# Moving the layer norms of a self-attention stage and of its router inside a two-layer perceiver block

## The diff under test

At the entrance, the statistics of batches 0 to 2 are no longer issued ahead of the last output projection of the cross-attention, but each just before the rows that use it; those of batch 3 are issued after the projection pieces of batch 0. The first step of `route(b)` is no longer issued at the end of batch b but, in batch b + 1, behind the exponentials and before a `fill()`; all later steps move down by one place. In batch 0 one `fill()` is taken out behind the exponentials, so its piece is issued by a later call.

```diff
@@ -1254,7 +1254,6 @@
-        t_rate = [norm_rate(b) for b in range(3)]
         while waiting:
             project_out(300)
@@ -1456,7 +1455,6 @@
             if b > 0:
                 fill()
-            route_step()
             need("pe", *tq, *tk)
@@ -1487,10 +1485,9 @@
             for h in range(16):
                 t = tick("act", act.activation(T2[:, h, :], T2[:, h, :], ACT.Exp, bias=M2[:, 1, h:h + 1], scale=0.125,
                                                accum_out=M2[:, 2, h:h + 1]))
+            route_step()
             fill()
             route_step()
-            if b == 0:
-                fill()
             tp, t_avb = turn(lambda j: P2[:, j:j + 4, :], lambda j: T2[:, j, :], 16, t, None, ["act", "dve"])
@@ -1539,16 +1536,14 @@
             routing[0] = route(b)
-            route_step()
-
-        t_n = [norm_rows(b, t_rate[b]) for b in range(2)] + [None] * 2
-        t_yt[0] = norm_turn(0, t_n[0], 6)
-        t_rate.append(norm_rate(3))
+
+        t_yt[0] = layernorm(0, 6)
+        t_n = [None] + [norm_rows(1, norm_rate(1))] + [None] * 2
         rest(project(0, 0))
         t_yt[1] = norm_turn(1, t_n[1], 7)
-        for b in range(2, 4):
-            t_n[b] = norm_rows(b, t_rate[b])
+        t_n[2] = norm_rows(2, norm_rate(2))
         rest(project(0, 1))
+        t_n[3] = norm_rows(3, norm_rate(3))
         t_yt[2] = norm_turn(2, t_n[2], 6)
         t_yt[3] = norm_turn(3, t_n[3], 7)
```

## The program it belongs to

```python
x = x + xattn(layernorm(x), ctx, ctx, mask, ...)   # L1_xattn, 16 heads, 2048 keys
x = x + attn(layernorm(x), wq, wk, wv, wo)         # L1_attn, 16 heads of 64, causal, rotary
x = x + ffn(layernorm(x), gate_w, w1, w2, w3)      # L1_ffn: softmax gate, top 2 of 8 experts

def _layernorm(x, eps=1e-05):
    m, v = mean(x), var(x)
    return (x - m) / sqrt(v + eps)
```

## The kernel as it stood

| | before |
|---|---|
| median of 3 runs | 1886.25 us (1884.95 to 1889.63) |
| profiled execution | 1884.95 us, span 1883.3 us |
| busy share of the span | PE 93%, PEld 76%, DVE 62%, ACT 52%, POOL 13% |
| mean granted TensorE clock | 0.97 |
| first scaling of the self-attention stage (L142) | 1307.44 us |
| residual adds of its batches 0 to 3 (L1523) | 1369.7 to 1502.7 us |
| L136 square root | 24 times, 0.20 us each, with 8 table loads of 1.28 us |
| L1488 exponentials | 64 times, 0.39 us each, with 4 table loads |

### Its profile

How to read it: one execution, slowest core, us unless ns; L and a number is a source line. 1 busy time by engine, 2 the same in 40 slices (tenths; PEclk the granted TensorE clock), 3 DMA queues, 4 the chain that set the end, 5 groups by cost and what they waited for, 6 DMA issues and landing times. The chain is left out here.

```text
span 1883.3 us, 25719 instructions
## 1 busy us (share of the span) xinstructions
PE 1751.3 (93%) x9446; PEld 1434.6 (76%) x9446; DVE 1170.5 (62%) x2453; ACT 983.6 (52%) x2033; POOL 240.8 (13%) x138
## 2 busy tenths in 40 slices
PE   6999999989898999999999999998999769889996
PEld 4788888867787789999899898885555457678785
DVE  4777777754634246667677677997444366676653
ACT  5666767642343235556566566885322355565552
POOL 0000000000000022112112211221211021221221
PEclk8999999999999999999999999998999879999998
DMA  6222222117501598878677676675300356775721
GB/s 237 89 101 90 93 87 101 68 56 285 168 1 36 196 291 274 239 230 246 192 237 228 207 223 199 183 224 217 126 6 7 145 181 220 250 274 197 261 63 58
DMA packets 147131, 310.01 MB, mean 165 GB/s; under 512 B 11472, under 2 KB 100816, under 8 KB 135440
## 3 DMA queue, kind: packets, MB, share of 16 engines
q1 hardware_dynamic: 145072, 301.85, 49.1%
q0 software_dynamic: 1920, 6.36, 1.0%
HBM read 226.88 MB, written 81.28 MB: 164 GB/s over the span
## 5 line engine op out<-in xcount | busy, mean ns | idle before, releaser
L1120 ACT CAST PTH<-bank 128x512 fp32r<-128x512 f32 x256 | 149.8, 585 | 164.7 <-PE bank L1115 164.7
L1122 DVE TENSOR_TENSOR PTL<-bank,PTH 128x512 fp32r<-128x512 f32 x256 | 175.9, 687 | 95.0 <-ACT PTH L1120 94.0
L1647 DVE TENSOR_TENSOR WS<-EW,WS 128x1024 fp32r<-128x1024 f32 (+1 forms) x120 | 150.4, 1263 | 72.0 <-ACT WS L1644 71.7
L1100 ACT ACTIVATE TT<-TT,MX 128x512 f32<-128x512 f32 x256 | 186.5, 729 | 8.6 <-DVE MX L1090 8.6
L1072 DVE CUSTOM_DVE_ANT_0 TT<-bank,MASK 128x512 f32<-128x512 f32 x256 | 173.9, 681 | 5.9 <-POOL MASK L1053 5.3
L1644 ACT CAST WS<-EW 128x1024 fp32r<-128x1024 f32 (+1 forms) x144 | 139.4, 977 | 50.1 <-PE bank L1664 45.8
L1115 PE MATMUL bank<-IDN,TT 128*128 128x128 f32 x1024 | 155.2, 274 | 4.0 <-DVE RS L1165 2.9
L101 PE MATMUL bank<-BCH,WKT 128*128 128x256 f32 x512 | 150.3, 294 | 5.5 <-DVE BCL L629 4.7
L102 PE MATMUL bank<-BCL,WKT 128*128 128x256 f32 x512 | 146.7, 287 | 0.0
L103 PE MATMUL bank<-BCH,WKT 128*128 128x256 f32 x512 | 146.7, 286 | 0.0
L1141 PE MATMUL bank<-PTH,VG 128*128 128x256 f32 x512 | 142.6, 300 | 0.2 <-DVE PTL L1122 0.2
(11 more groups left out here) (292 smaller groups left out, 4366.1 us busy)
## 6 DMA issues: line engine op xcount, KB each, us to landing
EW<-in_ewg SPq DMA_DIRECT2D x48, 1024.0 KB, 5.6
KST<-tmp_k SPq DMA_DIRECT2D x43, 768.0 KB, 5.7
tmp_k<-EKH SPq DMA_DIRECT2D x128, 256.0 KB, 2.8
EW<-in_ewg SPq DMA_DIRECT2D x24, 768.0 KB, 5.0
CT<-in_ctxT SPq DMA_DIRECT2D x32, 512.0 KB, 3.2
CN<-in_ctxN SPq DMA_DIRECT2D x32, 512.0 KB, 3.2
BCT<-in_ctxT SPq DMA_DIRECT2D x32, 512.0 KB, 3.5
tmp_k<-EKL SPq DMA_DIRECT2D x64, 256.0 KB, 2.8
```

What stands on the lines that cost most here:

```text
L1100: t_e[(n, kc)] = tick("act", act.activation(TT[:, sl, cs], TT[:, sl, cs], ACT.Exp, bias=MX[:, n % 4, 5:6], scale=SC1, accum_out=SUM[:, b % ...
L1120: t = tick("act", act.copy(PTH[:, q], bank[bk][:]))
L1122: t = free[bk] = tick("dve", dve.tensor_tensor(PTL[:, q], bank[bk][:], f(PTH[:, q]), ALU.subtract))
L1647: t_lo = tick(low, E[low].tensor_tensor(WS[:, s, 1, 0:n * w], src, f(WS[:, s, 0, 0:n * w]), ALU.subtract))
```

## A guess before measuring

The prediction took one chain of TensorE and ScalarE turns in causal self-attention as the bound. Terms -0.7 + 3.2 + 1.3 - 8 + 11.2 gave +7 us, with 1 to 2 us of clock about 8: 1894.5 us, range 1888 to 1900.

## Measured

Slower: a run takes 0.56% more time than it did.

Seven runs of the kernel after took 1899.25 us in the median (1895.25 to 1901.78), beside 1889.63 us (1884.95 to 1891.52) for the kernel before. The ratio of the means of these runs is 1.0056 (that of the medians 1.0051), 95% interval 1.0046 to 1.0067: slower by 0.56%, which on 1886.25 us is 10.6 us and gives 1896.8 us. The profiled execution took 1898.16 us, its span is 1896.5 us, its mean granted clock 0.966. TensorE still has 9446 products and is busy for 1756.4 us.

The account below looks back on a forecast made before the run.

Parts of the forecast that it names:

- The starts of batches 1 to 3, 8 us gained: Start of batches 1 to 3: query copy about 1.4 us earlier, norm transposes off the way to the scores; 8 us gained together.
- Behind the exponentials, 2.9 us each until the probabilities are turned: Batches 1 to 3, behind the last exponential: table load, root, reciprocal and scaling, transposes delay turning the probabilities; 2.9 us lost each.
- The table load, 1.28 us each: Batches 1 to 3, behind the last exponential: loading the square root's table costs 1.28 us, part of the 2.9 us lost each.
- The gate products, 1.0 us each, now in front of the values: Batches 1 to 3: eight passes that filled idle time before now delay the values, about 1.0 us.
- The lower clock, 1 to 2 us: TensorE: longer idle stretches hold its granted clock at the lower level somewhat longer, 1 to 2 us lost.
- The entrance, 0.7 us gained and 3.2 lost: Entrance: statistics leaving VectorE ahead of the last residual add gain 0.7 us; batch 3's, queued behind rotary products, cost 3.2 us.
- Batch 0 without its third projection piece behind the exponentials, 1.3 us: Batch 0: losing the piece that covered the exponentials gives about 2.3 us idle against some 1 us hidden later; +1.3 us.
- The way to a faster kernel, a table load hidden in ScalarE's waiting: ScalarE loads the table while still waiting, gate products stay hidden, shorter batch starts leave 1883 us; over 0.3% faster, chance 0.05.

## Looking back

### Why the prediction had the direction and came out short

The measured outcome is 10.6 us slower, ratio 1.0056; the forecast was 8.25 us slower, at 1894.5 us. The main cause is that the router's square root is issued on ScalarE behind the sixteen exponentials of each batch, while the norm's transposes, which need its result, stand on TensorE ahead of those of the probabilities. TensorE idled 5.75 us there in batch 1, where it had idled 1.31. With only the router's steps moved the kernel took 1.0067 times the time before (1.0046 to 1.0088, four runs); with the same steps, but the first one issued ahead of the scores, 0.9998 times (0.9989 to 1.0007, twelve runs). That is 0.69%, about 13 us (9 to 17, an estimate from the two intervals), for one place in the order; the two traces differ by 10.0 us. With the entrance and batch 0 changed as well, the times don't show the same gain (at the end of this section).

- **The starts of batches 1 to 3, 8 us gained.** Right: they went from 58.4 to 50.4 us, because ScalarE's query copy no longer waits behind the statistics, and the norm's transposes and their wait for a bank left the way to the scores.
- **Behind the exponentials, 2.9 us each until the probabilities are turned.** The mechanism was right, the size wrong, most of all in batch 1. The turn starts 4.8, 3.0 and 3.5 us after the last exponential; before the change it started 0.05 us after it. The step that failed: the forecast added up load, root, scaling and transposes and left out what was queued on VectorE behind the reciprocal. In batch 1 the rotary products ran only behind the scaling, until 1394.96, and held the bank of the norm's transposes 1.3 us longer than the row itself did; at the lower clock the transposes took 1.09 instead of 0.63 us. The Trainium skill, "TensorE: Matmul & The Clock Gate", section "Architectural detail: the array is 16× 32×32, not 1× 128×128", calls the queues of ScalarE and VectorE strict first-in first-out; the trace agrees: the first rotary product, which needed nothing from the root, started 0.47 us after the start of the scaling and not before it. With the gate products the forecast put this whole part at 11.2 us (its own terms, 2.9 and 1.0 three times, add up to 11.7); the stretches grew by 15.5 us in one trace and 13.1 in the other, the lower clock included.
- **The table load, 1.28 us each.** Right: with a plain copy instead of the root the kernel took 1.0035 times the time before (1.002 to 1.005), about 4 us less than with it, and the waits in batch 1 were shorter by 1.4 us. It is the smaller part: TensorE still idled 4.32 us in batch 1. The Trainium skill, "ScalarE: Activation LUTs", section "What ACT_TABLE_LOAD costs", gives 1283 ns for the load and another 1380 ns for a drain. The first agrees with the 1.28 us here; the second doesn't, and the measurement decides: the load starts 0.02 us after the last exponential and the root 0.02 us after the load.
- **The gate products, 1.0 us each, now in front of the values.** Right: 0.79, 0.79 and 1.51 us on the chain of waits.
- **The lower clock, 1 to 2 us.** Too small in the first trace at least, and it is what differs most between executions. Behind an idle stretch of 7.83 us in batch 3 the granted clock fell to 0.50, the lower of its two levels (1.2 and 2.4 GHz), and the 32 value products took 7.07 us in one trace of the kernel after and 5.03 in another; before, 5.13. With eight more products issued into the idle stretch the clock stayed at 1.00 there and the value products took 3.76; it fell in the output projection instead, which took 9.85 us against 9.56 and 8.53. The way from the last exponential of batch 3 to the end of its projection came to 29.7, 25.9 and 24.4 us in those three.
- **The entrance, 0.7 us gained and 3.2 lost.** The loss is right: from the end of the projections of batch 0 to the next ones 4.1 us instead of 0.9. The gain failed. The add moved up by 2 us, but the square root's table load, which had run ahead of the statistics' end, now started behind the first of them and lay open with 1.28 us (why it waited there isn't shown); the first transposes start 5.5 us after the start of the last projection product of the stage before, 5.4 before the change. The clock behind the new wait then cost 1.7 us, and an earlier stretch at the lower clock was 1.4 shorter. With the entrance alone changed the kernel took 1.0017 times the time before, 3.2 us more.
- **Batch 0 without its third projection piece behind the exponentials, 1.3 us.** Measured 2.2: the turn of the probabilities ended 0.8 us sooner, but 3.0 us came back behind it, where the piece (3.4 us) now stands ahead of the output projection and fills only about 1 us of waiting; 0.6 of the 3.0 are due to the lower clock.
- **The way to a faster kernel, a table load hidden in ScalarE's waiting.** It could not happen where the root was put, since ScalarE has no waiting between the last exponential and the root. Ahead of the scores both loads ran while ScalarE waited, and there the time was that of before.

What stays open: the kernel after with the first step ahead of the scores and nothing else changed took 1.005 times the time before (1.0031 to 1.007, four runs), where the same move gave 0.69% with the entrance and batch 0 as before. Its trace shows only 4.2 us more than before from the entrance to the end, 1.0022, and code-identical stretches differ by 3 us between executions. So in the kernel after the wait for the root is shown in the traces, but what it costs there is not settled by the times. The parts don't add up in the times either: 1.0067 for the router and 1.0017 for the entrance are more than the 1.0056 and 1.0058 of both with batch 0, by about as much as the intervals allow. The traces show an excess too: 10.3 us for the router (the longer span), 3.4 for the entrance and 2.2 for batch 0 make 15.9, beside the 13.2 and 11.2 us by which the two spans of the kernel after are longer. Whether that is more than the 3 us between executions of the same code isn't shown.

### What to carry to other kernels

A short dependent operation is priced by what stands behind it in its queue. A root put between the last exponential and the work that waits for it costs its table load, the operations that follow it, and everything that the next engine has queued behind its wait. Put such a step where its engine waits for something else, and issue what doesn't depend on it ahead of it. Here one line was worth about 13 us when the router's steps were the only change; with the rest of the change around it the times didn't resolve its worth, so such a gain is to be measured again in the kernel where it is wanted.

### What the runs showed of the hardware

An idle stretch of TensorE of the same length, 7.8 us, was followed by a lower granted clock of very different duration in two executions of one kernel: the 32 value products behind it took 7.07 and 5.03 us, and the way from the last exponential to the end of the output projection 29.7 and 25.9 us. A single trace can't price the clock there.
